# Gated linear attention: output projection as three f32r products in place of one f32 product

**Profile.** How to read it: one execution, slowest core, us unless ns; L and a number is a source line. 1 busy time by engine, 2 the same in 40 slices (tenths; PEclk the granted TensorE clock), 3 DMA queues, 4 the chain that set the end, 5 groups by cost and what they waited for, 6 DMA issues and landing times. The chain is left out here.

```text
span 2073.3 us, 42107 instructions
## 1 busy us (share of the span) xinstructions
PE 1988.5 (96%) x16914; PEld 1404.6 (68%) x16914; DVE 1519.1 (73%) x2466; ACT 1287.6 (62%) x2561; POOL 600.0 (29%) x480
## 2 busy tenths in 40 slices
PE   7999999999999999998999999999999999489997
PEld 6743333333333347987888888888888888378996
DVE  7889999999999978897646464646464644468774
ACT  3248888888888877776444445454545454256663
POOL 2200000000000014455334343434343433125454
PEclk9979999999999999999999999999999999789999
DMA  6832232223223222416212221212122212232221
GB/s 230 252 60 66 54 81 59 71 62 78 65 61 84 61 76 77 124 41 174 73 63 93 63 92 63 92 63 93 64 92 63 92 63 83 72 111 83 103 113 72
DMA packets 103491, 180.66 MB, mean 87 GB/s; under 512 B 24233, under 2 KB 65857, under 8 KB 98177
## 3 DMA queue, kind: packets, MB, share of 16 engines
q1 hardware_dynamic: 103296, 177.97, 28.1%
HBM read 138.48 MB, written 38.67 MB: 85 GB/s over the span
## 5 line engine op out<-in xcount | busy, mean ns | idle before, releaser
L741 DVE TENSOR_REDUCE att_sb_mx<-att_ps_psM 128x1 f32<-128x1024 f32 x512 | 624.4, 1221 | 26.9 <-PE att_ps_psM L980 23.3
L1194 ACT ACTIVATE att_sb_pt<-att_ps_psSO 128x512 f32<-128x512 f32 x1024 | 556.8, 597 | 94.6 <-PE att_ps_psSO L998 39.7
L980 PE MATMUL att_ps_psM<-stack_sb_k,stack_sb_q 48*128 48x512 f32 x1024 | 381.9, 454 | 5.0 <-DVE att_sb_mx L741 2.6
L998 PE MATMUL att_ps_psSO<-stack_sb_q,stack_sb_k 50*128 50x512 f32 x1024 | 373.3, 444 | 0.0
L1010 PE MATMUL att_ps_psSO<-att_sb_pt,stack_sb_v 128*32 128x256 f32 x4096 | 326.4, 391 | 8.6 <-ACT att_sb_osb L1187 8.6
L998 PEld LDWEIGHTS att_ps_psSO<-stack_sb_q,stack_sb_k 50*128 50x128 f32 x1024 | 153.1, 185 | 201.8 <-ACT att_sb_pt L1194 155.5
L1010 PEld LDWEIGHTS att_ps_psSO<-att_sb_pt,stack_sb_v 128*32 128x32 f32 x4096 | 82.0, 108 | 192.1 <-issue 102.5
L2317 ACT ACTIVATE glag_sb_sg<-att_ps_psM 128x512 f32<-128x512 f32 x64 | 38.3, 598 | 249.1 <-PE att_ps_psM L2077 249.0
L2544 DVE TENSOR_TENSOR glan_sb_dm<-att_ps_psSO,glan_sb_dm 128x512 f32<-128x512 f32 x128 | 82.2, 684 | 126.6 <-PE att_ps_psSO L2197 126.6
L980 PEld LDWEIGHTS att_ps_psM<-stack_sb_k,stack_sb_q 48*128 48x128 f32 x1024 | 156.8, 189 | 19.3 <-DVE att_sb_mx L741 16.4
L2681 POOL TENSOR_TENSOR glan_sb_dm<-glan_sb_dm,glaa_sb_masked 128x1024 f32<-128x1024 f32 x64 | 156.1, 2460 | 19.1 <-DMA glan_sb_dm<-decay_rows 19.1
(11 more groups left out here) (306 smaller groups left out, 4833.4 us busy)
## 6 DMA issues: line engine op xcount, KB each, us to landing
glan_sb_dm<-decay_rows SPq DMA_DIRECT2D x32, 1024.0 KB, 5.1
qk_parts<-stack_sb_part SPq DMA_DIRECT2D x32, 512.0 KB, 3.3
glai_sb_eg<-decay_exp SPq DMA_DIRECT2D x64, 256.0 KB, 6.1
moe_sb_gb<-gate_rows SPq DMA_DIRECT2D x8, 2048.0 KB, 7.7
stack_sb_q<-qk_parts SPq DMA_DIRECT2D x192, 64.0 KB, 3.0
stack_sb_k<-qk_parts SPq DMA_DIRECT2D x96, 128.0 KB, 4.4
att_sb_rb<-sums SPq DMA_DIRECT2D x32, 256.0 KB
attended<-att_sb_on SPq DMA_DIRECT2D x32, 256.0 KB, 4.9
```

The costliest lines, as they stand in the source:

```text
L741: nc.vector.tensor_reduce(mx[:, qh, 8 * r + c:8 * r + c + 1], psM[:, t % 2, :], AX.X, ALU.max).then_inc(maxima_taken, 1)
L980: mm = pe.matmul(psM[:, t % 2, c * ST:(c + 1) * ST], q[rs, g, qh, j, n * P:(n + 1) * P], k[rs, g, j, c * ST:(c + 1) * ST], start=True, sto ...
L998: pe.matmul(psS[:, ring_slot(pos), :], k[rs, g, j, s * P:(s + 1) * P], q[rs, g, qh, j, :], start=True, stop=True).then_inc(ring_done, 1)
L1194: nc.scalar.activation(pt[:, s % (LAG + 2), ORDER[i], :], psS[:, (pos + 1) % 3, :], ACT.Exp, scale=AD ** -0.5).then_inc(ring_taken, 1)
```

**Starting point.**

| | before |
|---|---|
| time, median of 3 runs | 2083.36 us (2083.22 to 2085.46) |
| the profiled execution: its time, its span | 2075.49 us, 2073.3 us |
| busy, share of the span: PE, DVE, ACT, POOL | 96%, 73%, 62%, 29% |
| L2114 PE MATMUL, output projection | x512, 117.5 us busy |
| L2597 DVE TENSOR_REDUCE, sum of squares | x32, mean 1994 ns |

**Reference program.**

```python
x = x + layernorm(L0_attn(layernorm(x)))
x = x + layernorm(L0_ffn(layernorm(x)))
x = x + layernorm(L1_gla(layernorm(x)))      # the stage of the change
x = x + layernorm(L1_moe(layernorm(x)))

def L1_gla(x):
    q, k, v = x @ Wq.T, x @ Wk.T, x @ Wv.T                  # [b, s, 16, 64]
    g = -softplus(x @ Wd.T + bd)
    out = scan(s_t = exp(g_t) * s_{t-1} + (k*sigmoid(x @ Wg.T))_t^T v_t;  o_t = q_t s_t)
    out = out * rsqrt(mean(out*out, -1) + eps) * norm_w     # over all 1024
    out = out * sigmoid(x @ Wog.T)
    return out @ Wo.T
```

**Modification.**

`yT` is split by VectorE into an f32r high part (a copy) and an f32r low part (a subtraction); 24 f32r matmuls take the place of 8 f32 ones in each chunk. `y_hi` lies where `osq` lies and `y_lo` where `yT` lies, so the sum of squares is taken ahead of the split, and the squares of the next chunk wait for the projection. The two squares of a chunk go ahead of the two copies of the values on ScalarE. The sum of squares and the split stand ahead of `normalize_x` and `decays` in VectorE's program; before, the sum stood behind them. `wo` is scaled by ScalarE and VectorE as its parts are made in slot 0; before, GpSimd scaled it in two passes. The wait for `osum` ahead of the last matmul is gone, since `ylo_ready` comes later.

```diff
--- before.py
+++ after.py
@@ -1872,7 +1872,7 @@
     def area(name, at, size):
         return Area(nc, "gla" + name, at, at + size)
 
-    early_v, early_o = area("a", stacks.v_at + 24 * kb, 11 * kb + 896), area("b", pt_at + 32 * kb, 12 * kb)
+    early_v, early_o = area("a", stacks.v_at + 24 * kb, 11 * kb + 896), area("b", pt_at + 32 * kb, 13 * kb)
     early_k, early_b = area("c", stacks.k_at + 28 * kb, 4 * kb), area("d", beside_at + 18 * kb, 12 * kb + 352)
     wx = area("e", stacks.part_at + 16 * kb, 8 * kb)
     projected_a, projected_b = area("f", stacks.part_at + 24 * kb, 2 * kb), area("g", stacks.part_at + 28 * kb, 4 * kb)
@@ -1905,16 +1905,23 @@
     st, mv, rs = early_v.sb("st", [P, NT, 6]), early_v.sb("mv", [P, NT, 2]), early_v.sb("rs", [P, 2, NT])
     st2, mv2, rs2 = early_v.sb("st2", [P, NT, 6]), early_v.sb("mv2", [P, NT, 2]), early_v.sb("rs2", [P, 2, NT])
     rs3 = early_v.sb("rs3", [P, 2, 1])
-    half, ident = f_.half, f_.ident
+    half, half_set, ident = early_v.sb("half", [P, NT]), m.sem("half_set"), f_.ident
     wd_parts, sg = projected_a.sb("wd_parts", [P, 2, KD, P], F32R), projected_b.sb("sg", [P, 2, ST])
     rows, z, state = projected_c.sb("rows", [HEADS, NC, P]), projected_c.sb("z", [HEADS, NC, P]), projected_c.sb("state", [P, J, GD])
     kg = projected_c.sb("kg", [P, 2, HID])
     eg = residuals.sb("eg0", [P, J, P]), residuals.sb("eg1", [P, J, P])
+    parts_at = Area(nc, "gla" + "u", residuals.at, residuals.end)
     osq, yT = residuals.sb("osq", [P, J, P]), residuals.sb("yT", [P, J, P])
+    y_hi, y_lo = parts_at.sb("y_hi", [P, J, P], F32R), parts_at.sb("y_lo", [P, J, P], F32R)
     dm = last_q.sb("dm0", [P, GH, P]), last_q.sb("dm1", [P, GH, P])
     kT, qe = hidden_k.sb("kT", [P, J, P]), hidden_k.sb("qe", [P, J, P])
     v = hidden_w.sb("v", [P, 2, HID])
-    wo = last_w.sb("wo", [P, J, D])
+
+    freed_b, freed_s = area("v", stacks.part_at + 26 * kb, 2 * kb), area("t", beside_at + 16 * kb, 2 * kb)
+    wo_at = Area(nc, "glawo", last_w.at, last_w.end)
+    wo, wo_lo = last_w.sb("wo", [P, J, D]), wo_at.sb("lo", [P, J, D], F32R)
+    wo_hi = [a.sb(f"wo_hi{j}", [P, D], F32R) for j, a in enumerate((
+        projected_c, projected_c, freed_b, freed_b, freed_s, freed_s, early_o, early_v))]
     q, og = last_v.sb("q", [P, J, HALF]), last_v.sb("og", [P, J, HALF])
     y = last_y.sb("y", [P, NT, D])
     psP = psM[:, 0, :].rearrange("p (b t) -> p b t", b=2)
@@ -1927,7 +1934,7 @@
 
     const_in, wd_in, wo_in, x_in, x_again = m.sem("const_in"), m.sem("wd_in"), m.sem("wo_in"), m.sem("x_in"), m.sem("x_again")
     w_in, w_hi_ready, w_lo_ready, xlo_ready = m.sems("w_in", 5), m.sem("w_hi_ready"), m.sem("w_lo_ready"), m.sem("xlo_ready")
-    const_set, wo_scaled, wd_hi_ready, wd_ready = m.sem("const_set"), m.sem("wo_scaled"), m.sem("wd_hi"), m.sem("wd_ready")
+    const_set, norm_halved, wd_hi_ready, wd_ready = m.sem("const_set"), m.sem("norm_halved"), m.sem("wd_hi"), m.sem("wd_ready")
     stats, rs_ready, xn_ready, turned, xT_ready = (m.sem(s) for s in ("stats", "rs_ready", "xn_ready", "turned", "xT_ready"))
     stats2, rs2_ready, yn_ready = m.sem("stats2"), m.sem("rs2_ready"), m.sem("yn_ready")
     z_done, z_ready, soft, sp_ready = m.sem("z_done"), m.sem("z_ready"), m.sem("soft"), m.sem("sp_ready")
@@ -1944,6 +1951,7 @@
     s_done, o_done, yT_ready, osq_ready, osum_ready = (
         m.sem(s) for s in ("s_done", "o_done", "yT_ready", "osq_ready", "osum_ready"))
     kv_done, decayed, state_ready, state_zero = (m.sem(s) for s in ("kv_done", "decayed", "state_ready", "state_zero"))
+    yhi_ready, ylo_ready, wo_hi_ready, wo_ready = m.sem("yhi_ready"), m.sem("ylo_ready"), m.sem("wo_hi_ready"), m.sem("wo_ready")
     out_done, square_ready, rs3_ready, y_ready = (m.sem(s) for s in ("out_done", "square_ready", "rs3_ready", "y_ready"))
     xo_ready, x_outd = m.sem("xo_ready"), m.sem("x_out")
     xv, ov = tokens(x), tokens(x_out)
@@ -2105,14 +2113,15 @@
             project(h, wv, h, u, n, v_done)
 
         def out_project(c):
-            pe.wait_ge(yT_ready, 2 * c + 2)
+            pe.wait_ge(ylo_ready, c + 1)
             wait_past(pe, y_ready, c)
             if c == 0:
                 pe.wait_ge(const_set, 1)
-                pe.wait_ge(wo_scaled, 2)
+                pe.wait_ge(wo_ready, J)
             for j in range(J):
-                pe.matmul(psW[:, 0:D], yT[:, j, :], wo[:, j, :], start=(j == 0), stop=(j == J - 1))
-            pe.wait_ge(osum_ready, c + 1)
+                pe.matmul(psW[:, 0:D], y_hi[:, j, :], wo_hi[j][:, :], start=(j == 0), stop=False)
+                pe.matmul(psW[:, 0:D], y_lo[:, j, :], wo_hi[j][:, :], start=False, stop=False)
+                pe.matmul(psW[:, 0:D], y_hi[:, j, :], wo_lo[:, j, :], start=False, stop=(j == J - 1))
             pe.matmul(psW[:, D:D + 1], osum[:, :], ones[:, :], start=True, stop=True).then_inc(out_done, 1)
 
         def decay_inputs(i, u):
@@ -2390,19 +2399,27 @@
                 if n % 2 == 0:
                     decay_exps(ni, nu, nn, 1)
                 keys_taken(ni, nn, 1)
+            wait_past(act, out_done, c if n or not first(i, 1) else 0)
             for g in range(2):
                 act.wait_ge(yT_ready, 2 * c + g + 1)
-                if g == 0:
-                    wait_past(act, osum_ready, c if n or not first(i, 1) else 0)
                 nc.scalar.activation(osq[:, 4 * g:4 * g + 4, :], psO[:, g, :, :], ACT.Square).then_inc(osq_ready, 1)
+            for g in range(2):
                 if ahead:
                     take_values(ni, nn, g)
+            if c == 0:
+                high_out()
             if n % 2 and ahead:
                 half_supertile(ni, nu, nn // 2, n == 1 and not last)
 
         def high(n, k):
             act.wait_ge(w_in[n], N_WOG if n == 4 else 16)
             nc.scalar.copy(weights[n][0][:, k, :], raws[n][:, k, :]).then_inc(w_hi_ready, 1)
+
+        def high_out():
+            act.wait_ge(wo_in, 16 * 4)
+            act.wait_ge(norm_halved, 1)
+            for j in range(J):
+                nc.scalar.activation(wo_hi[j][:, :], wo[:, j, :], ACT.Copy, scale=norm_w[:, j:j + 1]).then_inc(wo_hi_ready, 1)
 
         def first_heads():
             act.wait_ge(wd_in, 16)
@@ -2589,13 +2606,22 @@
             take_outputs(1)
             if n == 0 and past:
                 normalize_y(i - 1)
+            dve.wait_ge(osq_ready, 2 * c + 2)
+            nc.vector.tensor_reduce(osum[:, :], osq[:, :, :].rearrange("p j t -> p t j"), AX.X,
+                                    ALU.add).then_inc(osum_ready, 1)
+            dve.wait_ge(osum_ready, c + 1)
+            nc.vector.tensor_copy(y_hi[:, :, :], yT[:, :, :]).then_inc(yhi_ready, 1)
+            dve.wait_ge(yhi_ready, c + 1)
+            nc.vector.tensor_tensor(y_lo[:, :, :], yT[:, :, :], y_hi[:, :, :], ALU.subtract).then_inc(ylo_ready, 1)
+            if c == 0:
+                for j in range(J):
+                    dve.wait_ge(wo_hi_ready, j + 1)
+                    nc.vector.scalar_tensor_tensor(wo_lo[:, j, :], wo[:, j, :], norm_w[:, j:j + 1], wo_hi[j][:, :], ALU.mult,
+                                                   ALU.subtract).then_inc(wo_ready, 1)
             if n == 1 and not last:
                 normalize_x(i + 1, 1 - u)
             if n == 2 and not last:
                 decays(i + 1)
-            dve.wait_ge(osq_ready, 2 * c + 2)
-            nc.vector.tensor_reduce(osum[:, :], osq[:, :, :].rearrange("p j t -> p t j"), AX.X,
-                                    ALU.add).then_inc(osum_ready, 1)
             if n % 2 and ahead:
                 for g in range(2):
                     queries_decayed(ni, nn, g)
@@ -2724,6 +2750,7 @@
                 clear_state(i + 1)
 
         def first_root():
+            minus_half(nc, pool, half, half_set)
             inverse_root(nc, pool, rs, half, stats, LN, rs_ready)
 
         def first_state():
@@ -2731,15 +2758,11 @@
 
         def first_masks():
             pool.wait_ge(const_in, N_CONST)
+
+            nc.gpsimd.tensor_scalar(norm_w[:, :], norm_w[:, :], 0.5, None, ALU.mult).then_inc(norm_halved, 1)
             for g in range(2):
                 mask(0, 0, g)
             weigh_keys(0, 0, 0)
-            pool.wait_ge(wo_in, 16 * 4)
-            nc.gpsimd.tensor_tensor(wo[:, :, :], wo[:, :, :],
-                                    norm_w[:, :].rearrange("p (j c) -> p j c", c=1).to_broadcast([P, J, D]),
-                                    ALU.mult).then_inc(wo_scaled, 1)
-            pool.wait_ge(wo_scaled, 1)
-            nc.gpsimd.tensor_scalar(wo[:, :, :], wo[:, :, :], 0.5, None, ALU.mult).then_inc(wo_scaled, 1)
 
         def body(i, u, last):
             for n in range(NC):
```

**Outcome.** Run time stayed within half a per cent, down by 0.31%.

| | before | after |
|---|---|---|
| median | 2077.79 us (15 runs, 2074.09 to 2085.46) | 2072.88 us (15 runs, 2071.11 to 2076.0) |
| ratio to before | | 0.9969, 95% interval 0.996 to 0.9978 |
| the profiled execution: its time, its span | 2075.49 us, 2073.3 us | 2073.82 us, 2072.0 us |

The 15 runs of before hold the three of the first table. The kernel became 0.3% faster: 4.9 us by the medians, about 6 us by the ratio.

What follows compares the result with a forecast made beforehand. TensorE was taken to bound the stage; -19 + 8 + 4 + 4 - 1 = -4 us, moved to -8 us as likeliest because waits were high-side bounds, gave 2075 us, range 2063 to 2086.

Steps and rivals of the forecast that it cites:

- The saving: TensorE's output projection: 24 f32r matmuls (2.88 us) for 8 f32 ones (3.45 us), about 0.6 us in each of 32 chunks, 19 us.
- The wait behind slot 1: Copy and subtraction held up by GpSimd in slot 1; TensorE waits about 1 us for the low part per supertile, 8 us.
- The strongest case to the other side: Split meets GpSimd in slots 1 and 3, 2 us each: 32 us, partly hidden; ends near 2090 us; slower by over 0.2%: 0.14.
- The small waits: TensorE waits some tenths of a microsecond in slot 3 and in the step after the decays, together 4 us.
- The start: Taking GpSimd's two scaling passes out of the start gives back about 1 us.
- The end of the stage: At the end of the stage nothing covers the sum and the split, adding about 4 us once.
- The last step: Likeliest case for the whole kernel moved from the summed -4 us to -8 us, since waits were high-side bounds.

**Why the prediction was right, and where it was not.**

The forecast was 2075 us with a range of 2063 to 2086, and a gain. The kernel took 2072.88 us where the kernel before took 2077.79 us, ratio 0.9969.

**The main cause.** The stage is bound by TensorE. A chunk's output projection took 3.45 to 3.55 us as 8 f32 matmuls and takes 2.87 to 2.97 us as 24 f32r matmuls, which saves 17.3 us over the first 31 of 32 chunks. Against that stand 8.9 us of waits ahead of projections, nearly all for the low part, and 6 us at the end of the stage. With everything else kept and the product made f32 again the kernel took 2089.61 us, a ratio of 1.0046: the saving in the matmuls is the whole gain, and the rest of the change costs.

**The saving: right, a little large.** I took 0.120 us a matmul from the query projection, which has the same shape; it is 0.12 us here too. I forecast 0.57 us a chunk, rounded up to 0.6, and so 19 us for 32 chunks. Of the 1.7 us that 17.3 falls short, 0.6 is the last chunk, which is counted with the end of the stage, and 0.8 is my rounding. The rest comes from the projections that had to wait: there the first matmul stands 0.22 us ahead of the second, and 0.51 us are saved and not 0.57.

**The wait behind slot 1: right in mechanism, too large.** The step was that VectorE's copy and subtraction would be held up by GpSimd, the low part come about 1 us late, eight times. It was 0.7 us, seven times: 5 us in place of 8. That GpSimd is the reason was shown by letting its masks in slot 1 wait for the split: the copy went from 1.93 to 0.69 us, the subtraction from 3.31 to 1.23 us, and the wait vanished (the kernel took 2078.48 us all the same, since the masks then met VectorE's normalisations and TensorE waited for those). VectorE's sum over squares reads one SBUF tile and is not held up: at that place it took 2.04 us beside a busy GpSimd and 2.02 us with GpSimd held back. The Trainium skill, in "SBUF — State Buffer", section "SBUF: two separate sides", says that GpSimd and a VectorE operation in a 2-port mode, or one with two SBUF inputs where GpSimd's reads SBUF, exclude each other for the whole instruction, and that the one that starts first is not held up. The trace agrees: the subtraction has two SBUF inputs and took 2.1 us longer while GpSimd's masks, which read SBUF, ran; the copy ended 0.55 us after the GpSimd operation that was under way when it began; and in slot 2, where the subtraction began 0.1 us ahead of GpSimd's state decay, it took its 1.22 us and the decay 2.04 us in place of 1.06. The strongest case to the other side was that the split meets GpSimd in slot 3 as well and costs 2 us in each of the two. It does meet it there (subtractions of 2.8 to 3.3 us in seven supertiles), but TensorE waited 0.9 us there at most.

**The small waits: right together, by luck.** I gave 4 us to slot 3 and to the step after the decays. Behind slot 3 waits of 0.20 to 0.92 us came up in five supertiles, 2.6 us in all; after the decays none came up. Slot 1 of the first supertile, where ScalarE and VectorE now make the weights' parts, waited 1.1 us, which I had not in the sum. Which supertiles wait behind slot 3 changes from one trace to the next (with only the last chunk changed, five did, 2.4 us in all, but not the same five); what decides it is not shown.

**The start: right.** Freeing GpSimd of its two scaling passes was to give back 1 us. TensorE's wait for the first decayed queries, 0.96, 0.97 and 0.59 us in three profiles of the kernel before, is gone in the kernel after.

**The end of the stage: mis-sized.** I gave 4 us for the sum and the split that nothing covers, and had no term for the clock. The wait grew by 4.5 us, and 1.4 us came on top: after 5.4 us of idle time TensorE's granted clock was at the lower level (0.54 on average over the last projection), so that the last 24 f32r matmuls took 4.99 us where 8 f32 ones had taken 3.56. With the split ahead of the sum for the last chunk alone, the idle time was 2.89 us, the clock 1.00, the projection 2.94 us, and the kernel took 2069.37 us.

**The last step: not supported, and the number was helped by luck.** My terms added up to -4 us, and I moved the likeliest case to -8 us on the feeling that waits were estimated high. The waits ahead of the projections were (8.9 us where I had 12), but the end of the stage was too low (6 us where I had 4) and the saving too high, so the errors nearly cancelled. From 960 us to the end of TensorE's last projection the kernel after gained 3.1 to 3.7 us against three profiles of the kernel before, near my own sum of -4. The 2075 us also rest on 2083.36 us, the median of the first three runs of the kernel before; fifteen runs gave 2077.79 us, and from there -8 would have meant 2070 us and -4 2074 us. The medians say 4.9 us for the whole kernel and the ratio about 6. The part of it that does not lie in the stage (1 to 3 us) is not settled; three profiles of the kernel before reach the first residual load at 1026.8 to 1028.6 us, the kernel after at 1027.1 us, so that point varies by as much from one execution to the next.

**What to carry to other kernels.**

When a matmul is split into cheaper parts, price the making of the parts as a wait and not only as busy time: ask when the last part is ready and when TensorE comes for it, above all where no other chunk covers it, at the end of a stage. A wait on the critical engine is not gained by taking it away: two repairs removed it and made the kernel 5 us or more slower than the change, since new waits came up behind. Letting GpSimd's masks wait for the split took 2078.48 us against 2072.88 us, because the masks then held up VectorE's normalisations. Moving the projection of the odd chunk behind the first pair of output gates took 2079.38 us, because the projection had covered the time in which ScalarE empties the bank that the gates need: TensorE waited for ScalarE there 15 times, 10.4 us in all. A place in the order that looks free may be cover for a third engine, so read what that engine does in the meantime.

**What the runs showed of the hardware that I had not expected.**

- After 5.4 us without work TensorE began at the lower clock and did 21 of 24 matmuls at 0.21 us; after 2.9 us without work, in the same place, it ran at 0.12 us from the start. Three other kernels with 5.4 us of idle time there also got the lower clock, for a part of the projection or most of it (4.37 and 4.82 us for 24 f32r matmuls, 5.64 us for 8 f32 ones that take 3.56 us at the full clock). An idle stretch can so cost more than its length, by an amount that differs between these traces.
- The hold-up between VectorE and GpSimd goes both ways: a pair of GpSimd masks took 6.21 us in place of 4.83 us, and the state's decay (128x512) 1.53 us on average in place of 1.06, so the split also slows an engine that it shares no data with. The operation that had begun first kept its own length (the subtraction 1.22 us, ahead of a decay of 2.04 us).
